# Fifteen more edge groups counted in the message stage of a two-layer graph network, and eleven fewer counted in the second layer

### What does this kernel compute?

```python
h = relu(layernorm(x))
# layer 0: messages
node_feat = mlp(h, W_node)                      # linear, relu, batch norm
edge_feat = mlp(edge_attr, W_edge)
msg = mlp(concat(h[src], h[dst], edge_feat), W_msg)
x = x + segment_sum(msg, dst) + node_feat
# layer 1: graph convolution
h = relu(layernorm(x))
norm = dinv[src] * dinv[dst]                    # dinv = deg ** -0.5
f = segment_sum((h @ W_gcn)[src] * norm, dst)
x = x + relu(f @ W1 + b1) @ W2 + b2
```

### What was edited?

The early groups go from 100 to 115, each spread over seven steps, so every step of the message stage but the last has three tiles (before: two or three, 21 in eight steps). The gathered groups go from 30 to 26, so the second layer gathers 134 blocks (536 gathers), not 155 (620). What is left, 13 groups, not 24, is counted in the second layer: 273 tiles, not 504. The timeline there has one tile in every four ticks, not two: 1092 ticks, not 1008, and a late group's sums run over 48 ticks. One constant row moves to another buffer, since the table of relative destinations of 115 groups takes more of the old one.

```diff
-EARLY = 8
-NEARLY = 100
+EARLY = 7
+NEARLY = 115
 PER_STEP = -(-GT // EARLY)
...
-TAIL = 30
+TAIL = 26
...
-        iota_le = x_flat[:, X5 + HB:X5 + HB + P // 2].bitcast(BF16)
+        iota_le = dinv[:, 0:P // 2].bitcast(BF16)
...
-        TT = 2
+        TT = 4
         TG = TT * GT
         ALL = ND * TG
-        LQ, L_PART, L_PLACE, L_ADD = 24, 30, 32, 34
+        LQ, L_PART, L_PLACE, L_ADD = 48, 54, 56, 58
         EQ, E_PART, E_PLACE, E_ADD = 9, 10, 12, 14
         late_ends = [(w + 1) * TG + 4 for w in range(ND)]
         starts = [4 + e * (ALL + TG - 24) // NE for e in range(NE)]
```

### What did one profiled run look like?

The page is one execution under the profiler, slowest core; times in us unless marked ns, Lnnn a source line. Parts: engine busy times, 40 slices in busy tenths (PEclk is TensorE's granted clock), DMA queues, the critical chain, the costliest instruction groups (busy, mean ns, idle before and its releaser), DMA issues. The chain is left out here.

```text
span 5404.4 us, 121177 instructions
## 1 busy us (share of the span) xinstructions
PE 4482.3 (83%) x34828; PEld 3244.0 (60%) x34828; DVE 3672.8 (68%) x12821; ACT 3334.1 (62%) x7086; POOL 3855.4 (71%) x3988
## 2 busy tenths in 40 slices
PE   6787847888888888888888888888888798999998
PEld 5421115666666666666665665666666676888888
DVE  3699966777777776777777777777777664444444
ACT  3587855766666666666676676666666543444442
POOL 2777775777777777777777777777777645777772
PEclk7555557888888888888889888888888757999997
DMA  4754543444444444444444444444444414666664
GB/s 141 223 137 133 137 108 92 122 122 121 112 119 122 121 121 120 121 122 121 121 122 123 122 121 118 113 122 120 122 122 122 131 38 129 216 210 213 209 214 174
DMA packets 374047, 729.27 MB, mean 135 GB/s; under 512 B 155476, under 2 KB 228132, under 8 KB 360340
## 3 DMA queue, kind: packets, MB, share of 16 engines
q1 hardware_dynamic: 216732, 362.57, 20.5%
q0 software_dynamic: 123184, 169.03, 14.7%
q10 hardware_dynamic: 33480, 189.91, 9.7%
HBM read 502.83 MB, written 218.24 MB: 133 GB/s over the span
## 5 line engine op out<-in xcount | busy, mean ns | idle before, releaser
L1006 POOL DMA_INDIRECT gbuf<-a_tab,src_i x2672 | 2615.2, 979 | 847.4 <-issue 734.1
L1201 ACT ACTIVATE x_all<-psum 128x588 fp8e4<-128x588 f32 x2100 | 1454.5, 695 | 838.5 <-PE psum L1188 818.5
L1125 PE MATMUL psum<-mo 128*97 128x128 f32 x6448 | 1026.7, 308 | 7.2 <-DVE acc L1139 7.2
L1106 DVE TENSOR_TENSOR pre<-psum,gbuf 128x384 f32<-128x384 f32 x806 | 449.3, 557 | 843.1 <-issue 469.3
L1093 PE MATMUL psum<-rhs,lhs 128*128 128x96 f32 x6448 | 971.0, 301 | 0.0
L1125 PEld LDWEIGHTS psum<-mo 128*97 128x97 f32 x6448 | 836.7, 183 | 217.8 <-issue 210.5
L1093 PEld LDWEIGHTS psum<-rhs,lhs 128*128 128x128 f32 x6448 | 921.4, 219 | 63.7 <-issue 7.9
L1991 POOL DMA_INDIRECT sq<-t_tab,src_i x620 | 611.7, 987 | 188.9 <-issue 141.1
L1188 PE MATMUL psum<-sq,wide_rows 128*128 128x294 bf16 x2100 | 484.9, 318 | 313.9 <-DVE wide_rows L1177 306.2
L1188 PE MATMUL psum<-x_all,wide_rows 128*128 128x294 bf16 x2100 | 486.9, 319 | 298.3 <-DVE wide_rows L1177 292.1
L647 POOL DMA_INDIRECT gbuf<-a_tab,src_i x536 | 511.7, 955 | 226.0 <-issue 161.4
(11 more groups left out here) (259 smaller groups left out, 5982.1 us busy)
## 6 DMA issues: line engine op xcount, KB each, us to landing
adj_tab<-x_all ACTq DMA_DIRECT2D x100, 1568.0 KB
gbuf<-a_tab,src_i POOLq DMA_INDIRECT x3224
x_all<-dst_row SPq DMA_DIRECT2D x806, 64.0 KB
nf<-adj_tab SPq DMA_DIRECT2D x50, 896.0 KB
x_all<-adj_tab SPq DMA_DIRECT2D x50, 800.0 KB
gbuf<-adj_tab SPq DMA_DIRECT2D x50, 768.0 KB
x_all<-attr_parts SPq DMA_DIRECT2D x403, 72.0 KB
x_all<-attr_parts ACTq DMA_DIRECT2D x795, 36.0 KB
```

The lines of the kernel that those rows point to most:

```text
L1006: g.indirect_dma_start(gbuf[:, k % 4, t, :], None, a_tab[:, :], bass.IndirectOffsetOnAxis(ap=src_i[:, first + t:first + t + 1], axis=0)).t ...
L1106: dve.tensor_tensor(pre[:, k % 2, :, :], ps_m(k), gbuf[:, k % 4, :, :], ALU.add).then_inc(m_pre.sem, 1)
L1125: ins = pe.matmul(ps_s(k), mo[:, k % MB, t, W:W + C + 1], mo[:, k % MB, t, 0:W + C], start=(t == 0), stop=(t == SUP - 1))
L1201: act.activation(stage[:, e % 2, :, j * SLOT:(j + 1) * SLOT].rearrange("p (b h) s -> p b h s", b=2), ps_e(n).rearrange("p b (h s) -> p b h ...
```

### How fast was the old version?

| what | us |
|---|---|
| time, median of three (lowest, highest) | 5400.26 (5397.35, 5403.83) |
| profiled execution: its time, its span | 5406.46, 5404.4 |
| message gathers, first and last start | 845.9, 4295.0 |
| second-layer gathers, first and last start | 4514.2, 5313.6 |
| busy over the span: PE | 4482.3 |
| busy: POOL (GpSimd) | 3855.4 |
| busy: DVE (VectorE) | 3672.8 |
| busy: ACT (ScalarE) | 3334.1 |

### Faster or slower?

The kernel now needs 1.2% less time.

The changed kernel takes 5333.19 us (median of four, 5328.86 to 5339.01) against 5398.81 us: a ratio of 0.9879, interval 0.9866 to 0.9891, 66 us less. The forecast was 5370 us, faster.

What follows compares the result with a forecast made beforehand. GpSimd's gathers were taken to bind the message stage, TensorE's sum the second layer, where GpSimd and TensorE were full. Plus 30 and minus 60 made about minus 30 us: 5370 us, range 5325 to 5435.

Steps and rivals of the forecast that it cites:

- the step that failed: Message stage: GpSimd's 2672 gathers bind it, so the 315 tiles moved in, 15% more, run mostly in slack.
- what leaks out: Message stage: longer waits of gathers in steps at a low clock and gathers stretched by VectorE's writes, estimated plus 30 us.
- 45 us as waiting: Message stage before: of 847 us idle between gathers, 802 us were gaps of 0.30 us, only some 45 us true waiting.
- TensorE's own sum: Second layer: GpSimd and TensorE both full, TensorE decides: tiles minus 58, sums plus 17, blocks minus 15 to 20 us.
- the 0.25: Second layer: a tile's counting takes TensorE 0.25 us by the timeline's starts, so 231 tiles fewer save 58 us.
- the 15 to 20 us: Second layer: 21 gathered blocks fewer, with fewer waits for VectorE's one-hot rows, save TensorE 15 to 20 us, an estimate.
- The loads: Second layer: loads from HBM rise from 208 to some 250 GB/s, at a DMA share of 0.62 before; expected to fit.
- The strongest way to the slower side: Message stage: three tiles every step miss the gathers' pace below clock 0.86; plus 100 us, about 5440 us; slower's chance 0.21.

### Why the forecast had the way right and the gain too small

**What made the kernel faster.** The second layer was held by two engines at once, and the change relieved both. Before, its 620 gathers followed each other at 0.30 us and never waited (GpSimd), and TensorE was busy for 192 of 200 us. Each half alone gives less or costs time. With the 315 tiles moved and all 620 gathers left, the gathers still took 783 us and the kernel 5418 us; with the end of that timeline shortened by 84 ticks as well, 5375 us, 24 under before. With the 84 gathers removed, their 84 tiles counted in the second layer and none moved out of it, the gathers waited 158 us for TensorE and the kernel took 5451 us, 51 above before. Both together gave 66 us: the second layer fell by 60 us, and the message stage took its 315 tiles for nothing.

**The message stage, the step that failed.** I held that the gathers bind this stage and that the 315 tiles run mostly in slack, and put 30 us on what leaks out: longer waits of the gathers, and gathers stretched by VectorE. The first half is right, and the price was wrong. The stage took 3439 to 3446 us in three kernels with the tiles and 3442 to 3454 us in three without: with them 5 us less in the mean, within its own spread of 12 us. The gathers' mean went from 979 to 978 ns. Their waits did not grow either: beyond 0.30 us a gather they came to 6 us after the change, 21 before. (I had read 45 us as waiting before; 12 of them lie ahead of the stage's first gather, and the rest comes of gaps nearer 0.305 than 0.30 us.) The term of plus 30 us measured zero or slightly less; without it the same sum gives minus 60 and about 5340 us. Of the 36 us between the forecast gain of 30 and the measured 66, this one term makes 30.

**The second layer.** I took TensorE's own sum to decide once both are full, and forecast minus 58 to 60 us (its terms add up to minus 56 to 61); it came to minus 60. That TensorE decides is borne out for the changed kernel: its gathers wait for TensorE, 30 us in all, and TensorE was idle for only 43 of the stage's 775 us (50 of 835 before). That the number fits so closely is in part luck, as the errors of the terms cancel. Counted from each of TensorE's starts to its next, waits included, over the whole stage before and after:

| TensorE's time in the second layer | before | after | change | forecast |
|---|---|---|---|---|
| tiles counted (504, 273) | 141 | 73 | -68 | -58 |
| products of the counted groups' sums | 576 | 589 | +13 | +17 |
| gathered blocks (155, 134) | 58 | 51 | -7 | -15 to -20, with fewer waits |
| all else | 60 | 62 | +2 | 0 |

A tile took 0.28 us in the mean before and 0.27 after; the 0.25 had been read from one of them. The waits for one-hot rows, which I had counted on for a part of the 15 to 20 us, only went from 17.4 to 15.2 us. The end of the stage behind the last gather grew from 36 to 67 us, since the finer timeline starts its last early group 57 ticks after its last counted tile, not 13. By this count it is no loss here: TensorE was busy in it (59 of 64 us) with work that it has to do in any case. No run shortened this end in the changed kernel.

**The loads** of counted groups fitted, as expected: 249 GB/s at a DMA share of 0.74 (4900 to 5100 us), and TensorE waited for them twice, 2.9 us in all.

**The strongest way to the slower side** was that three tiles in every step miss the gathers' pace when the granted clock falls below 0.86. The clock did not fall: over the stage it was 0.87 before and 0.90 after. With extra products for TensorE alone (one tile's two counting products done twice in 300 steps of the kernel before) it was 0.89, and the time stayed the same (5397 us, ratio 0.9996): the stage has room for TensorE at each of these clocks. The Trainium skill, page "TensorE: Matmul & The Clock Gate", Part 1, says that the default is the throttled state and that activity releases it; the traces agree in direction, with time at half clock in this stage of 923 us before, 789 with the extra products and 718 after the change.

### What carries over to other kernels?

Where two engines fill a stage, an edit that relieves only one of them can show little or a loss, and both edits together can pay in full (here 24 us less or 51 more alone, 66 less together); price a trade by the fuller engine after each half. The message stage, paced by GpSimd's gathers at gaps of 0.30 us, took 15% more tiles on the other engines for nothing, as the gathers did not begin to wait; so look at the pacing engine's gaps, not at the other engines' shares, before adding a safety term. A fixed timeline's end, after the pacing engine has run out of work, is a term of its own: with GpSimd pacing the second layer, shortening it was worth 43 us (5418 to 5375) with the same work, 38 of them in the end itself (71.7 to 33.7). Where TensorE paced that layer, an end of 67 us cost nothing of its own by the count of its starts; no run tested it.

### What did the runs show of the hardware?

Gathers are longer in the mean while VectorE writes one-hot rows beside them. In the second layer before, the 295 gathers that overlapped for over 0.1 us with a 128-wide one-hot row (L2036) took 1.03 us in the mean, and the 287 that overlapped with none 0.95 us. With fewer tiles counted there the mean fell from 987 ns (504 tiles) to 966 (273), 960 and 957 (189); in the run with all 620 gathers, 189 tiles and the shorter end that is 18 us. With the 84 gathers removed and no tile moved (588 tiles) it was 979, so the number of tiles alone does not set it. The Trainium skill, page "SBUF — State Buffer", section "Who interferes with whom", says that GpSimd and VectorE share one pair of ports, and that with a VectorE instruction in a mode of two ports, whichever of the two issued first holds the pair for the whole instruction. The trace agrees that gathers beside such rows are longer, by 0.08 us in the mean, and shows neither a lock nor the mode in which the rows ran. The message stage has the same split, 1.01 us beside such a row and 0.95 beside none, yet with 15% more rows the gathers' mean stayed the same (979 to 978 ns); why it did not grow there stays open.

TensorE's granted clock ahead of the message stage differs between executions with the same code there. Over the first 845 us it was 0.99 in the run with the tiles moved and all gathers left, and 0.54 in the one that also shortened the end; the first addition of gathered rows came at 846.8 and 846.5 us, so this clock cost nothing that the traces show. It was 0.53 in the profiled execution before and 0.99 in the one after the change, which is most of the difference between their mean clocks over the whole execution, 0.815 and 0.904. The changed kernel's other three executions had 0.83, with times from 5329 to 5339 us around the profiled one's 5335. The clock of a stage has therefore to be read by window.
